# Two-layer graph kernel: the row sums of E taken from a column of ones in the source tiles

### What does this kernel compute?

```python
# N = 4096 nodes, D = 256 features, adj is 0/1 with a full diagonal
deg  = maximum(adj.sum(-1), 1)
x    = layernorm(x + relu((adj_normed @ x + x) @ W0 + b0))          # layer 1; adj_normed = adj (+ I) scaled by 1/deg
# layer 2, on the layer-normed x (called x1 in the kernel)
h    = x @ W_sa
s    = (h @ a_left)[:, None] + (h @ a_right)[None, :]
e    = where(adj != 0, exp(-leaky_relu(s, 0.01)), 0)
x_a  = (e / (e.sum(1) + 1e-5)) @ h
x_b  = adj @ (x @ W_gcnb) + b_gcnb
g_a  = sigmoid([adj @ x, x] @ Wa.T + ba);  g_b = sigmoid([adj @ x, x] @ Wb.T + bb)
out  = layernorm(x + sigmoid(g_a * x_a + g_b * x_b))
```

### What was edited?

The parts of x1 get a 257th column, one in the high part and zero in the low part. A step's two 128-column slices now are columns 0 to 127 and 129 to 256, so that column 128 of x1 is left out and the ones take the place of the last column. Since a row of x1 sums to zero, column 128 is minus the sum of the others, and its weight row is subtracted from every other weight row, by GpSimd, once. The last row of the transposed product of `ehi` and `elo` then holds the row sums, and a unit column in `Wsa_sb` passes them on to column 256 of the product. GpSimd's running sum, the `row_sums` matmuls and VectorE's wait for GpSimd in a step are gone. The exponentials alternate between two PSUM banks from the second chunk on, and the products with the two weights have one bank each, but for the last chunk, where each tile has banks of its own. In layer 1 both transposes of a tile now stand ahead of its four units of matmuls.

```diff
@@ -48,7 +48,8 @@
     JU = NT // UNITS
 
 
-    x1_dram = nc.dram_tensor("x1_parts", [N, 2 * D], F32, kind="Internal").ap()
+    DR = D + 1
+    x1_dram = nc.dram_tensor("x1_parts", [N, 2 * DR], F32, kind="Internal").ap()
     sl_dram = nc.dram_tensor("s_left", [NT, P], F32, kind="Internal").ap()
     spill_dram = nc.dram_tensor("adj_spill", [SPILL, P, NG * CHUNK], F32, kind="Internal").ap()
...
@@ -109,13 +110,13 @@
         pT_hi = keep("pT_hi", [P, D], F32R)
         pT_lo = keep("pT_lo", [P, D], F32R)
         u = keep("u", [P, D], F32)
-        x1p = keep("x1p", [P, 2, 2 * D], F32R)
+        x1p = keep("x1p", [P, 2, 2 * DR], F32R)
 
 
         unit_size = JU * 2 * D * mybir.dt.size(F32)
-        xs, _, at = sb("xs", [P, XS_SLOTS, PACK, 2 * D], F32R, at=a_raw)
-        assert at <= a_rowb
-        slB0, _, at = sb("slB0", [P, CHUNK], F32, at=a_rowb)
+        xs, _, at = sb("xs", [P, XS_SLOTS, PACK, 2 * DR], F32R, at=a_raw)
+        assert at - XS_SLOTS * P <= a_rowb
+        slB0, _, at = sb("slB0", [P, CHUNK], F32, at=max(at, a_rowb))
         slT1, _, at = sb("slT1", [NT, P], F32, at=at)
         assert at <= a_af0
         af, _, at = sb("af", [P, AF_SLOTS, CHUNK], F32R, at=a_X)
...
@@ -125,9 +126,7 @@
         elo, _, at = sb("elo", [P, EH_SLOTS, CHUNK], F32R, at=at)
         assert at <= a_X + 2 * unit_size
         slB, _, at = sb("slB", [P, NB - 1, CHUNK], F32, at=a_X + 2 * unit_size)
-        acc, _, at = sb("acc", [P, CHUNK], F32, at=at)
-        acc_first, _, at = sb("acc_first", [P, CHUNK], F32, at=at)
-        xe, _, at = sb("xe", [P, 2, 2 * D], F32, at=at)
+        xe, _, at = sb("xe", [P, 2, 2 * DR], F32, at=at)
         w, _, at = sb("w", [P, 2, D], F32, at=at)
         r, _, at = sb("r", [P, 2, D], F32, at=at)
...
@@ -164,11 +164,9 @@
 
 
         accA, accE = bank[2:4], bank[0:2]
-        e1x = bank[6]
-        qE, qA = [bank[4][:, 0:D], bank[4][:, D:2 * D]], [bank[5], bank[7]]
-        qE_last = [bank[4][:, 0:D], bank[6][:, 0:D]]
-        den_ps = bank[7]
-        DEN = D + 4
+        e1x = bank[6:8]
+        qE, qA = [bank[4]] * TPB, [bank[5]] * TPB
+        qE_last, qA_last = [bank[4], bank[6], bank[2], bank[0]], [bank[5], bank[7], bank[3], bank[1]]
 
         s_const = sem("s_const")
         s_past = sem("s_past")
...
@@ -404,11 +401,18 @@
             xs_in(5, 5)
             for i in range(2):
                 sp.wait_ge(s_x1out[i], 16 * NT // 2)
-            sp.dma_start(Wsa_sb[:, :, :], Wsa.rearrange("(c p) n -> p c n", p=P)).then_inc(s_w3, 16)
-            sp.dma_start(Wg_sb[:, :, 0:D], Wg.rearrange("(c p) n -> p c n", p=P)).then_inc(s_w3, 16)
+            kept = ((0, P, 0, 0), (0, P - 1, 1, DROPPED + 1), (P - 1, P, 1, DROPPED))
+            for p0, p1, c, d in kept:
+                sp.dma_start(Wsa_sb[p0:p1, c, 0:D], Wsa[d:d + p1 - p0, :]).then_inc(s_w3, 16)
+                sp.dma_start(Wg_sb[p0:p1, c, 0:D], Wg[d:d + p1 - p0, :]).then_inc(s_w3, 16)
+                for a, v in enumerate((Wa, Wb)):
+                    sp.dma_start(Wg_sb[p0:p1, c, D + a:D + a + 1],
+                                 v[0:1, d:d + p1 - p0].rearrange("o (p b) -> (o p) b", b=1),
+                                 allow_slow_non_contiguous=True).then_inc(s_w3, 16)
+            for a, W in enumerate((Wsa, Wg)):
+                sp.dma_start(Wrow[:, a, 0:D], on_all(W[DROPPED:DROPPED + 1, :])).then_inc(s_w3, 16)
             for a, v in enumerate((Wa, Wb)):
-                sp.dma_start(Wg_sb[:, :, D + a:D + a + 1], v[0:1, 0:D].rearrange("o (c p) -> p c o", p=P),
-                             allow_slow_non_contiguous=True).then_inc(s_w3, 16)
+                sp.dma_start(Wrow[:, 1, D + a:D + a + 1], on_all(v[:, DROPPED:DROPPED + 1])).then_inc(s_w3, 16)
             sp.dma_start(bgB[:, :], on_all(bg.rearrange("(o n) -> o n", o=1))).then_inc(s_w3, 16)
...
@@ -457,7 +461,9 @@
             pool.memset(ones[:, :], 1.0).then_inc(s_const, 1)
             for c, v in enumerate((-0.5, -1.0, EPS_NORM, 1.0)):
                 pool.memset(consts[:, c:c + 1], v).then_inc(s_const, 1)
-            pool.wait_ge(s_const, 6)
+            pool.memset(x1p[:, :, D:DR].bitcast(F32), 1.0).then_inc(s_const, 1)
+            pool.memset(x1p[:, :, 2 * DR - 1:2 * DR].bitcast(F32), 0.0).then_inc(s_const, 1)
+            pool.wait_ge(s_const, 8)
             pool.affine_select(out=ident[:, :], in_=ident[:, :], compare_op=ALU.not_equal, fill=1.0,
                                base=0, pattern=[[-1, P]], channel_multiplier=1).then_inc(s_const, 1)
 
@@ -499,45 +505,20 @@
             tile(NT, 0)
 
 
-            def sum_step(n, k):
-
-
-                if k == 0:
-                    return
-                pool.wait_ge(s_em, n + 1)
-                if k > 1:
-                    pool.wait_ge(s_rs, n)
-                if k == 1:
-                    after(pool, s_rs, n - 1)
-                    pool.tensor_tensor(acc_first[:, :], em[:, 0, :], em[:, 1, :], ALU.add).then_inc(s_rs, 2)
-                elif k < FIRST_SUMS:
-                    pool.tensor_tensor(acc_first[:, :], acc_first[:, :], em[:, k % EM_SLOTS, :], ALU.add)\
-                        .then_inc(s_rs, 1)
-                elif k == FIRST_SUMS:
-                    pool.tensor_tensor(acc[:, :], acc_first[:, :], em[:, 0, :], ALU.add).then_inc(s_rs, 1)
-                else:
-                    pool.tensor_tensor(acc[:, :], acc[:, :], em[:, k % EM_SLOTS, :], ALU.add).then_inc(s_rs, 1)
-
-            pool.wait_ge(s_mm, UNITS * NT)
-            for k in range(NT):
-                sum_step(k, k)
-                if k in (6, 13):
-                    tile(NT + (k + 1) // 7, (k + 1) // 7)
+            for m in (NT + 1, NT + 2):
+                tile(m, m - NT)
+            pool.wait_ge(s_w3, 16 * 17)
+            for whole, row, n in ((Wsa_sb, 0, D), (Wg_sb, 1, DG)):
+                for c in range(KC):
+                    pool.tensor_tensor(whole[:, c, 0:n], whole[:, c, 0:n], Wrow[:, row, 0:n], ALU.subtract)\
+                        .then_inc(s_wd, 1)
+            pool.memset(Wsa_sb[:, 0, D:DG], 0.0).then_inc(s_wd, 1)
+            pool.memset(Wsa_sb[:, 1, DR:DG], 0.0).then_inc(s_wd, 1)
+            pool.tensor_copy(Wsa_sb[:, 1, D:DR], ident[:, P - 1:P]).then_inc(s_wd, 1)
+
             with pool.Fori(0, NB - 1) as p:
-                for k in range(NT):
-                    if k == FIRST_SUMS:
-                        pool.wait_ge(s_denp, p + 1)
-                    for t in range(TPB):
-                        if k == EPI[t] + GATED:
-                            pool.wait_ge(s_w1, p * TPB + t + 1)
-                        if k == EPI[t] + RESIDUAL:
-                            pool.wait_ge(s_mv, p * TPB + t + 1)
-                        if k == EPI[t] + NORMED:
-                            pool.wait_ge(s_res, p * TPB + t + 1)
-                    sum_step(p * NT + NT + k, k)
-                    for t in range(TPB):
-                        if k == EPI[t] + RESIDUAL:
-                            norm_scale(t % 2, s_mv, p * TPB + t + 1, s_rstd1, p * TPB + t)
+                for t in range(TPB):
+                    norm_scale(t % 2, s_mv, p * TPB + t + 1, s_rstd1, p * TPB + t)
             for t in range(TPB):
                 nt = (NB - 1) * TPB + t
                 norm_scale(t % 2, s_mv, nt + 1, s_rstd1, nt)
...
@@ -642,18 +623,18 @@
                 act.activation(qsr[:, columns(first, last)], dots[:, 1, columns(first, last)], ACT.Exp, scale=-SLOPE)\
                     .then_inc(s_tabe, 1)
 
-            def step(n, sl, slot, k):
+            def step(n, sl, slot, k, first=False):
 
                 T, b = group_of(k // PACK), k % PACK
                 after(act, s_afu, n - AF_SLOTS + 1)
                 chunk = adjw[:, bass.ds(slot, 1), T:T + 1, :].bitcast(U8)\
                     .rearrange("p a g (i b) -> p (a g i) b", b=PACK)[:, :, b]
                 act.activation(af[:, k % AF_SLOTS, :], chunk, ACT.Copy, bias=-ZERO).then_inc(s_af, 1)
-                after(act, s_em, n)
+                after(act, s_em, n if first else n - 1)
                 if not isinstance(n, int):
                     past(act)
-                act.activation(e1x[:, :], sl, ACT.Exp, bias=nsr[:, T * PACK + b:T * PACK + b + 1],
-                               scale=SLOPE - 1.0).then_inc(s_e1, 1)
+                act.activation(e1x[0 if first else k % 2][:, :], sl, ACT.Exp,
+                               bias=nsr[:, T * PACK + b:T * PACK + b + 1], scale=SLOPE - 1.0).then_inc(s_e1, 1)
                 if not isinstance(n, int) or n > 0:
                     high(n, k)
 
...
@@ -682,7 +663,8 @@
                     act.wait_ge(s_tab, len(EARLY) + 3)
             act.wait_ge(s_slB[1], 16)
 
-            act.wait_ge(s_w3, 16 * 5)
+            act.wait_ge(s_wd, 7)
+            act.wait_ge(s_em, NT)
             for whole, hi in ((Wsa_sb, Wsa_hi), (Wg_sb, Wg_hi)):
                 act.copy(hi[:, :, :], whole[:, :, :]).then_inc(s_oh, 1)
 
...
@@ -832,7 +814,7 @@
```

(117 more changed lines are left out.)

### What does the profiler show before the change?

The page is one execution under the profiler, slowest core; times in us unless marked ns, Lnnn a source line. Parts: engine busy times, 40 slices in busy tenths (PEclk is TensorE's granted clock), DMA queues, the critical chain, the costliest instruction groups (busy, mean ns, idle before and its releaser), DMA issues. The chain is left out here.

```text
span 1002.7 us, 18364 instructions
## 1 busy us (share of the span) xinstructions
PE 950.5 (95%) x4490; PEld 782.4 (78%) x4490; DVE 864.0 (86%) x1702; ACT 691.0 (69%) x1266; POOL 499.8 (50%) x547
## 2 busy tenths in 40 slices
PE   4889999999999989999999999999999999999993
PEld 3668888888888768888788788788878878878873
DVE  5488888888888978799799889979979989997986
ACT  6767666666663658776767777777777777777751
POOL 1233233223322657565656656656656665656661
PEclk9999999999999999999999999999999999999997
DMA  9999989888873344543344333333323334232421
GB/s 334 320 346 301 362 259 282 267 278 268 271 220 121 105 147 185 200 137 119 141 166 148 110 117 123 112 137 109 138 99 132 114 111 140 102 141 107 146 67 49
DMA packets 54042, 176.37 MB, mean 176 GB/s; under 512 B 6354, under 2 KB 20466, under 8 KB 45170
## 3 DMA queue, kind: packets, MB, share of 16 engines
q1 hardware_dynamic: 54002, 175.94, 52.2%
HBM read 159.12 MB, written 16.79 MB: 175 GB/s over the span
## 5 line engine op out<-in xcount | busy, mean ns | idle before, releaser
L519 POOL TENSOR_TENSOR acc<-acc,em 128x512 f32<-128x512 f32 x184 | 271.6, 1476 | 182.6 <-DVE w L956 82.4
L1103 PE MATMUL bank<-X,af 128*128 128x512 f32 x1024 | 261.0, 404 | 5.6 <-DVE X L744 4.8
L902 DVE TENSOR_TENSOR elo<-em,ehi 128x512 fp32r<-128x512 f32 x256 | 260.7, 1019 | 0.0
L893 DVE SCALAR_TENSOR_TENSOR em<-bank,qsr,af 128x512 f32<-128x512 f32 x256 | 190.6, 744 | 56.5 <-ACT bank L655 53.6
L1103 PEld LDWEIGHTS bank<-X,af 128*128 128x128 f32 x1024 | 187.9, 191 | 43.4 <-issue 5.6
L655 ACT ACTIVATE bank<-slB,nsr 128x512 f32 (+1 forms) x256 | 175.1, 684 | 53.8 <-DVE em L893 51.6
L651 ACT ACTIVATE af<-adjw 128x512 fp32r (+1 forms) x256 | 161.0, 629 | 65.6 <-PE bank L1194 61.5
L1193 PE MATMUL bank<-af,xs 128*128 128x512 f32 x512 | 202.2, 395 | 2.6 <-DVE otA_lo L911 2.6
L1204 PE MATMUL bank<-ehi,xs 128*128 128x512 f32 x512 | 201.7, 394 | 3.0 <-ACT ehi L664 2.6
L1205 PE MATMUL bank<-ehi,xs 128*128 128x512 f32 x512 | 200.7, 392 | 0.0
L1194 PE MATMUL bank<-af,xs 128*128 128x512 f32 x512 | 200.2, 391 | 0.0
(11 more groups left out here) (97 smaller groups left out, 1044.4 us busy)
## 6 DMA issues: line engine op xcount, KB each, us to landing
raw<-in_adj_dram SPq DMA_DIRECT2D x128, 512.0 KB, 5.1
xs<-x_parts SPq DMA_DIRECT2D x64, 1024.0 KB, 4.8
x_parts<-x1p SPq DMA_DIRECT2D x32, 256.0 KB, 5.7
xe<-x_parts SPq DMA_DIRECT2D x32, 256.0 KB, 3.6
X_in<-in_x_dram SPq DMA_DIRECT2D x8, 512.0 KB, 8.7
xres<-in_x_dram SPq DMA_DIRECT2D x32, 128.0 KB, 4.0
adj_spill<-adjw SPq DMA_DIRECT2D x2, 2048.0 KB, 8.5
adjw<-adj_spill SPq DMA_DIRECT2D x2, 2048.0 KB, 9.7
```

Of the source, the lines that this page charges most:

```text
L519: pool.tensor_tensor(acc[:, :], acc[:, :], em[:, k % EM_SLOTS, :], ALU.add).then_inc(s_rs, 1)
L893: dve.scalar_tensor_tensor(out=em[:, k % EM_SLOTS, :], in0=e1x[:, :], scalar=qsr[:, col:col + 1], in1=af[:, k % AF_SLOTS, :].bitcast(F32), ...
L902: dve.tensor_tensor(elo[:, (k - 1) % EH_SLOTS, :], em[:, (k - 1) % EM_SLOTS, :], ehi[:, (k - 1) % EH_SLOTS, :].bitcast(F32), ALU.subtract) ...
L1103: ins = pe.matmul(bank[i][:, :], af0[:, unit, j * P:(j + 1) * P], X[:, unit * JU + j, :], start=(unit == 0 and j == 0), stop=(unit == UNIT ...
```

### How long did it take before?

| what | value |
|---|---|
| median of 3 runs (range) | 1004.01 us (1003.26 to 1006.96) |
| the profiled execution: its time, its span | 1004.53 us, 1002.7 us |
| TensorE matmul busy | 950.5 us, 95% |
| VectorE busy | 864.0 us, 86% |
| ScalarE busy | 691.0 us, 69% |
| GpSimd busy | 499.8 us, 50% |
| weight loads of the steps (PEld, lines 1193 to 1208), mean | 188 to 190 ns |
| distance between two 512-column matmuls of a step, by the timeline | 0.227 us |
| `elo` on VectorE (line 902), mean between 500 and 900 us | 1064 ns |
| the same instruction at 708.54 us | 0.67 us |
| GpSimd's `acc` add (line 519), x184 | 271.6 us, 1476 ns each |

### Faster or slower?

Run time went up by 1.6%.

| kernel | median | ratio to the kernel before, 95% interval |
|---|---|---|
| before | 1004.71 us (1003.26 to 1006.96, 4 runs) | |
| changed | 1020.43 us (1019.86 to 1021.26, 4 runs) | 1.0155 [1.0134, 1.0177] |

The change makes the kernel 1.6% slower, about 16 us, where 24 us less were forecast. The profiled execution after has a span of 1019.5 us.

A forecast was written before the change was run, and what follows sets the result against it. The prediction took TensorE to bound layer 2 and summed 1004 - 17.8 (row sums and waits for GpSimd) - 5 (other TensorE waits) - 1 (tail) = 980 us. Its range was 973 to 990 us in 8 of 10 cases.

The forecast's parts named there:

- 24 us less: Whole kernel: forecast to go from 1004 to 980 us, by savings of 17.8, 5 and 1 us.
- what is added: Extra weight-matmul columns, a tiny VectorE add per tile, 514-element rows, first-chunk weight transfers and GpSimd subtractions: called small, no term.
- The row sums and the waits for GpSimd: Layer 2: TensorE's waits for GpSimd's running sum, 9.4 us, and the eight single-column matmuls per chunk, 8.4 us, go: 17.8 us.
- 6 us more: 5 us regained from TensorE's waits for high and low parts, and 1 us in the tail, where VectorE's work is the chain.
- The 1.5 us for the tail: Tail: TensorE's wait for GpSimd's running sum shown there, added to 7.9 us in seven chunks to make 9.4 us.
- The 5 us out of TensorE's 8.8 us of other waits: 340 to 985 us: of 8.8 us waiting for ScalarE's high and VectorE's low parts, 5 us counted as regained.
- The new order of transposes in layer 1: Layer 1: the new order should neither gain nor lose more than 2 us.
- TensorE sets the time: Layer 2: TensorE, busy 246 of 250 us, bounds it; faster work on other engines saves only what TensorE now waits.
- The small weight transfers: First chunk: small weight transfers, counted among the small additions, without a term in the sum.
- The way to the other side: Slices at odd columns: if loads grew from 189 to 240 ns, 2560 matmuls cost 33 us more, 1013 us in all.
- The chance of only 0.05 for slower: Whole kernel: slower by over 0.5% given 0.05, within 0.5% 0.03, faster by over 0.5% 0.92.

### Why was the prediction wrong?

The kernel became 1.6% slower, 1020.43 us against 1004.71, because three things that the change brought along cost more than the row sums had. The prediction called what is added small and put no term for it into its sum; that is the step that failed, and the three cost 20 + 10 + 15 us. The largest is VectorE's loop over the chunks. In the compiled program it starts at VectorE's instruction 890, where it had started at 946, and is 284 instructions long. At each of its five jumps back VectorE stood still 4.7 us; TensorE waited 0.5 + 2.4 us for its low parts and started the next matmuls, some eight of them, 0.43 instead of 0.23 us apart. With 56 idle instructions (waits that are already fulfilled) ahead of the loop, and nothing else changed, the gaps went, the instruction queue moved 10 packets instead of 34, and the ratio to the kernel before fell from 1.0155 to 0.9953.

| what | ratio without it | worth |
|---|---|---|
| place of VectorE's loop | 1.0155 to 0.9953 | 0.0202, 20 us |
| weight transfers of 127 rows | 1.0155 to 1.0057 | 0.0098, 10 us |
| starts of the slices (and the wider row) | from 1.0155 - 0.0202 - 0.0098 = 0.9855, an estimate for both others mended, to 0.9703 measured with all three | 0.0152, 15 us |

What is left is the gain of the idea, 1 - 0.9703 = 0.0297 or 30 us. The third row is a remainder, so the four numbers add up to the measured loss by construction. Two other figures bear it out: the loop and the transfers mended together, in rows padded to 528 elements, measured 0.9826, close to 0.9855; and a step went from 2.33 to 2.27 us when the slices and rows went back, which over 256 steps is 15 us. The kernel with all three mended has no column of ones and so leaves out the row sums. The 30 us are therefore what the new order of work gives when its layout costs nothing. Of the repairs, only the moved loop was run in a kernel that computes the whole result, at 1002.13 us.

Point by point:

- **The row sums and the waits for GpSimd: 17.8 us on TensorE's path, and 6 us more.** The direction was right: with the weights loaded in 128 rows, the loop moved and the slices where they were, the kernel took 976.6 us against 1006.9 before, a gain of 30 us where 24 were forecast. That the size came so near is in part luck. The 1.5 us for the tail were counted twice: they are the length of GpSimd's last add, and TensorE's wait for it is already one of the seven waits that make 7.9 us, by the timeline of the kernel before:

```profile
976.14 1.05 PE L1217 MATMUL bank<-consts,acc 128*128 128x1 f32 x8 [1.34 <-POOL acc L519]
```

So the row sums and these waits come to 16.3 us, not 17.8. The 5 us out of TensorE's 8.8 us of other waits were about right: 3.3 us of them are left in that kernel. More came from two places. The first chunk went from 81.4 to 76.0 us, 5.4 us, where each later one went from about 82.4 to 79.1 us, 3.3 us; TensorE's waits for high and low parts in the first chunk fell from 4.4 to 1.5 us. And layer 1 became shorter, as the next point says.
- **The new order of transposes in layer 1: no more than 2 us either way.** By the traces it brought more. Layer 2 starts at 317.8 to 321.3 us in the six kernels with the new order, median 319.7, and at 321.3 to 326.0 us in the five with the old one, median 323.4. That is about 4 us, with one trace of each kernel and no run in which the order alone is changed.
- **TensorE sets the time.** Only half true, and the trace could have said so. The kernel before, with slices that make a step 2.34 instead of 2.27 us, has 256 x 0.07 = 18 us more of matmuls and takes the same time, ratio 1.001. TensorE's waits for GpSimd, 7.9 us, vanish instead. Something else needed about as long for a chunk as TensorE did. The sign was a VectorE busy 225 of 250 us whose low-part subtraction took 1064 ns beside GpSimd's adds; in the changed kernel it takes 681 ns. That this something is VectorE with GpSimd is read from TensorE's waits and not shown: the single exponential bank, which made ScalarE and VectorE take turns, went in the same change, and no run puts either back alone.
- **The small weight transfers, called small and placed in the first chunk.** This step failed. The queue that issues them also issues the source tiles. Of four transfers of 127 rows the last three held it for 3.1 + 5.9 + 5.7 us. With 128 rows each is issued in about 0.43 us, TensorE's wait of 8.6 us for source tiles is gone, and the kernel is 10 us faster. By the Trainium skill, "DMA: Bandwidth & Descriptors", section "Why a DMA increments its semaphore by 16 and not by 1", a transfer is spread over the largest number of engines, up to 16, that divides the slowest dimension of both its sides: 16 for 128 partitions and 1 for 127. The trace agrees in so far as the three slow issues are of 127 rows; on how many engines they ran was not read from it.
- **The way to the other side: weight slices at odd columns, whose loads grow to 240 ns, 33 us.** This was a real cost, given too small a chance. But it came another way and at half the size. The loads stay at 190 to 191 ns, and the matmuls stand 0.233 instead of 0.227 us apart. Over 2560 matmuls that is 15 us. Odd columns are not the point either. In the kernel before, slices that start at odd columns or at multiples of 32 or 128 bytes give 2.32 to 2.34 us a step, and those at multiples of 256 or 512 bytes give 2.27. In the changed kernel with padded rows, multiples of 16 and 64 bytes give 2.32 and 2.31.
- **Not seen at all: the place of the loop.** The sum priced instructions and waits, and left out that removing instructions ahead of a loop moves it. The chance of only 0.05 for slower rested on nothing being added but a few small operations. The Trainium skill, "Runtime: NRT & Kernel Launch", section "Instruction fetch mechanics", says that instructions are fetched in blocks of 256 with room for two, and that a taken branch to a block outside that window forces a fetch ahead of any execution. By that rule, the gaps belong to a loop that has come to touch three blocks. The packets of the instruction queue, 34 against 10, and the moved loop agree; where the block borders lie no run here shows.

What stays open is the mechanism of the third cost: which rule makes 256 bytes good and 128 bad is not settled by these runs, all spacings but the odd columns were run in one kernel only, and the 256 bytes were tried in the kernel before alone. Only one other place of the loop was tried, so how far it may move is open too.

### What carries over to other kernels?

Before a change shortens a program with loops, compare where each engine's loop begins and ends in the compiled program, and look in the profile for idle time at every pass of the loop that ended with "issue", which means that the engine waited for nothing that the profile shows. Here 56 idle instructions took away 20 us. Do not let a column of ones break the layout of matrix slices, nor the remainder of a matrix be loaded in an awkward number of rows. These runs speak for slices that start at multiples of 256 bytes and for loads of 128 rows; a kernel that does both and still computes the row sums was not run. And where several engines are busy 90% or so, slow the one that is thought to bound the kernel, as was done here with the slices: a time that stays the same says that another one bounds it too.

### What did the runs show of the hardware?

- At a loop's jump back VectorE stood still 4.7 us, five times, and the instruction queue moved 34 packets. The same loop 56 instructions further on had none of these gaps, with 10 packets.
- Behind another transfer of 127 rows, one of 127 single elements held the issuing queue for 5.7 to 5.9 us; a column of 128 single elements took 0.43 to 0.82 us.
- With weight slices whose starts lie multiples of 256 or 512 bytes apart, ten 512-column matmuls take 2.27 us; with starts that are multiples of only 4, 16, 32, 64 or 128 bytes they take 2.31 to 2.34 us, and the loads stay at 187 to 191 ns.
- A 128x512 subtraction on VectorE took 1064 ns on average while GpSimd added tiles of the same size, and 681 ns in the changed kernel, where it did not.
- A pause of TensorE of 2.4 us was followed by a granted clock of 0.72 over the next 3 us and 0.57 over the 2 us after that.
